# Graph attention on one core: edge groups written out, ScalarE's table reads moved ahead of a wait, VectorE's messages and additions in turn

### What is the reference?

```python
def _gat_layer(x, src, dst, W, b, a, Wr):
    xl = (x @ W + b).reshape(-1, H, F)
    s = jax.nn.leaky_relu(xl[dst] + xl[src], SLOPE)
    logits = jnp.einsum('ehf,hf->eh', s, a)
    m = jax.ops.segment_max(logits, dst, num_segments=N)
    ex = jnp.exp(logits - m[dst])
    denom = jax.ops.segment_sum(ex, dst, num_segments=N)
    alpha = ex / denom[dst]
    out = jax.ops.segment_sum(xl[src] * alpha[:, :, None], dst, num_segments=N)
    out = out + (x @ Wr)[:, None, :]
    return jax.nn.elu(out).mean(axis=1)
...
for l in range(3):
    h = _gat_layer(h, src, dst, W[l], b[l], attn[l], Wr[l])
x = _layernorm(x + h)
x = _layernorm(x + relations(x))   # segment_sum over dst of x[src] @ weight[edge_type]
```

### What does the change do?

The bodies of an edge pass are written out for all 26 times 16 steps on SyncE, TensorE, ScalarE and VectorE, in place of a first, a looped and a last body; the loop over the layers stays. ScalarE reads the table values for the tiles of step i + 2 ahead of its wait for z. VectorE reads the message's places at the start of its step and takes messages and additions in turn, one slot of each.

```diff
--- before.py
+++ after.py
@@ -740,13 +740,9 @@
 
         def steps(eng, l, step):
 
-            for i in range(RING):
-                step(0, i, l)
-            with eng.Fori(1, BODIES - 1) as n:
+            for n in range(BODIES):
                 for i in range(RING):
                     step(n, i, l)
-            for i in range(RING):
-                step(BODIES - 1, i, l)
             for i in range(ADD):
                 step(BODIES, i, l)
 
@@ -818,13 +814,9 @@
                     if i % PER == PER - 1:
                         load_masks(n, i, isinstance(n, int) and n == 0 and i < 2 * PER)
 
-                for i in range(RING):
-                    loads(0, i)
-                with sp.Fori(1, BODIES - 1) as n:
+                for n in range(BODIES):
                     for i in range(RING):
                         loads(n, i)
-                for i in range(RING):
-                    loads(BODIES - 1, i)
 
         @block.gpsimd
         def _(pool):
@@ -1032,11 +1024,13 @@
                 keep(PAIRS - 2, 1, False)
                 keep(PAIRS - 1, 0, False)
 
-                def copy_tiles(n, i, l):
+                def look_up(n, i):
 
                     first = n * (RING * GROUP) + i * GROUP
-                    last = count_of(act, e, "need", first + (GROUP - 1), TILE_GROUPS)
-                    ats = places(mybir.EngineType.Activation, first, GROUP)
+                    return count_of(act, e, "need", first + (GROUP - 1), TILE_GROUPS), places(mybir.EngineType.Activation, first, GROUP)
+
+                def copy_tiles(n, i, l, last, ats):
+
                     act.wait_ge(landed, l * TILE_GROUPS + last)
                     act.sem_inc(k["begun"], 1)
                     for s in range(GROUP):
@@ -1074,6 +1068,8 @@
                         nc.scalar.activation(msg[:, j % 2, :, :, D],
                                              weight[:, j // PER % 2, :].rearrange("p (h s) -> p s h", h=HEADS)[:, part * GROUP:part * GROUP + GROUP, :],
                                              ACT.Copy).then_inc(p_ready, 1)
+                    if stage(n, i, -2):
+                        last, ats = look_up(n, i + 2)
                     if stage(n, i, 0):
 
                         act.wait_ge(z_ready, g + 1)
@@ -1081,12 +1077,12 @@
                             act.wait_ge(logits_ready, g - 1)
                         nc.scalar.activation(zl[:, i % 2, :], ps_z[i % 2], ACT.Copy, scale=0.2).then_inc(z02_ready, 1)
                     if stage(n, i, -2):
-                        copy_tiles(n, i + 2, l)
+                        copy_tiles(n, i + 2, l, last, ats)
                     if stage(n, i, -1):
                         turned_hot(n, i + 1, l)
 
-                copy_tiles(0, 0, l)
-                copy_tiles(0, 1, l)
+                copy_tiles(0, 0, l, *look_up(0, 0))
+                copy_tiles(0, 1, l, *look_up(0, 1))
                 turned_hot(0, 0, l)
                 steps(act, l, step)
                 act.wait_ge(elu_in, l + 1)
@@ -1162,21 +1158,27 @@
                         dve.wait_ge(z02_ready, g + 1)
                         nc.vector.tensor_tensor(zl[:, i % 2, :], ps_z[i % 2], zl[:, i % 2, :], ALU.max).then_inc(zl_ready, 1)
 
-                    def message():
-
+                    if stage(n, i, MESSAGE):
                         j = (i - MESSAGE) % RING
+                        ats = places(mybir.EngineType.DVE, n * (RING * GROUP) + (i - MESSAGE) * GROUP, GROUP)
+
+                    def weights():
+
                         b = l * BATCHES + batch_of(n, i - MESSAGE)
-                        ats = places(mybir.EngineType.DVE, n * (RING * GROUP) + (i - MESSAGE) * GROUP, GROUP)
                         if j % PER == 0:
                             dve.wait_ge(exp_done, b + 1)
                             nc.vector.tensor_copy(w_dve, weight[:, j // PER % 2, :]).then_inc(weight_kept, 1)
                         dve.wait_ge(weight_kept, b + 1)
-                        p = w_dve.rearrange("p (h s) -> p s h", h=HEADS)[:, j % PER * GROUP:j % PER * GROUP + GROUP, :]
-                        dve.wait_ge(p_ready, g - (MESSAGE - 1))
-                        for s in range(GROUP):
-                            last = nc.vector.tensor_tensor(msg[:, j % 2, s, :, 0:D], tiles[:, bass.ds(ats[s], 1), :].rearrange("p a (h f) -> p (a h) f", h=HEADS),
-                                                           p[:, s, :].unsqueeze(2).to_broadcast([P, HEADS, D]), ALU.mult)
-                        last.then_inc(msg_ready, 1)
+
+                    def message(s):
+
+                        p = w_dve.rearrange("p (h s) -> p s h", h=HEADS)[:, j % PER * GROUP + s, :]
+                        if s == 0:
+                            dve.wait_ge(p_ready, g - (MESSAGE - 1))
+                        done = nc.vector.tensor_tensor(msg[:, j % 2, s, :, 0:D], tiles[:, bass.ds(ats[s], 1), :].rearrange("p a (h f) -> p (a h) f", h=HEADS),
+                                                       p.unsqueeze(2).to_broadcast([P, HEADS, D]), ALU.mult)
+                        if s == GROUP - 1:
+                            done.then_inc(msg_ready, 1)
 
                     def scan_ahead():
 
@@ -1267,6 +1269,7 @@
                     scans = i % PER == ROWS_AT % PER and stage(n, i, ROWS_AT)
                     chains = i % PER == CHAIN_AT % PER and stage(n, i, CHAIN_AT)
                     peaks = i % PER == REST_AT % PER and stage(n, i, REST_AT)
+                    messages = stage(n, i, MESSAGE)
                     if sums and (i - ADD) % PER == 0:
                         shrink_acc()
                     if scans:
@@ -1275,6 +1278,9 @@
                         take_rows()
                     if peaks:
                         take_cols()
+                    if messages:
+                        weights()
+                        message(0)
                     if sums:
                         add(0)
                     if scans:
@@ -1283,20 +1289,24 @@
                         carry()
                     if peaks:
                         peak_left()
-                    if stage(n, i, MESSAGE):
-                        message()
+                    if messages:
+                        message(1)
                     if sums:
                         add(1)
                     if chains:
                         give_sides()
                     if peaks:
                         peak_right()
+                    if messages:
+                        message(2)
                     if sums:
                         add(2)
                     if chains:
                         give_fall()
                     if peaks:
                         under_peak()
+                    if messages:
+                        message(3)
                     if sums:
                         add(3)
                     if stage(n, i, 0):
```

### What does the profiler show before the change?

One profiled execution on the slowest core, in us unless ns is written; L12 is line 12 of the kernel. 1 busy time (PEld: TensorE's weight loads), 2 busy tenths in 40 slices (PEclk: granted clock), 3 DMA queues, 4 the chain that ended last, 5 costly groups with the idle time before them and its releaser, 6 DMA issues. The chain is left out here.

```text
span 9265.3 us, 232290 instructions
## 1 busy us (share of the span) xinstructions
PE 6460.0 (70%) x46814; PEld 5358.8 (58%) x46815; DVE 5751.8 (62%) x19515; ACT 3025.3 (33%) x10154; POOL 5929.2 (64%) x6281
## 2 busy tenths in 40 slices
PE   5788888888678888888867888888883434444443
PEld 2677777777267777777726777777771333333333
DVE  2577777777367777777736777777776333333334
ACT  1444444444244444444424444444442100000000
POOL 0777777775077777767507777776650577777775
PEclk5899999999599999999959999999996655555555
DMA  2334443333044443333304444433333311111111
GB/s 80 107 108 110 109 109 105 106 106 93 27 108 108 109 110 107 106 105 106 91 28 109 109 109 110 108 106 104 105 89 132 129 26 26 26 26 26 26 27 33
DMA packets 1048806, 802.56 MB, mean 87 GB/s; under 512 B 235924, under 2 KB 934628, under 8 KB 1047768
## 3 DMA queue, kind: packets, MB, share of 16 engines
q1 hardware_dynamic: 831300, 428.69, 15.9%
q0 software_dynamic: 200704, 360.13, 15.8%
q10 hardware_dynamic: 15764, 4.80, 0.2%
HBM read 713.71 MB, written 79.13 MB: 86 GB/s over the span
## 5 line engine op out<-in xcount | busy, mean ns | idle before, releaser
L855 POOL DMA_INDIRECT ring<-table,index x4692 | 4437.6, 946 | 2345.7 <-issue 1315.2
L1494 POOL DMA_INDIRECT rows<-rel_table,index x1564 | 1475.7, 944 | 622.5 <-issue 370.3
L1159 DVE TENSOR_TENSOR acc<-acc,bank 128x130 f32 x4992 | 1416.7, 284 | 429.6 <-issue 193.8
L1579 PE MATMUL bank<-rows,hot_r 128*128 x3328 | 816.7, 427 | 1151.0 <-POOLq L1484 1102.7
L1043 ACT ACTIVATE xs<-ring 128x128 f32 x4992 | 1140.5, 297 | 1356.6 <-issue 1136.5
L949 PE MATMUL bank<-msg,ring 128*128 128x130 f32 x9984 | 1455.9, 287 | 87.8 <-DVE acc L1159 82.2
L1579 PEld LDWEIGHTS bank<-rows,hot_r 128*128 128x128 f32 x3328 | 740.6, 327 | 1227.8 <-issue 1227.8
L932 PE MATMUL bank<-zl,slide 128*32 128x128 f32 x9984 | 1350.1, 279 | 0.0
L919 PE MATMUL bank<-hotT,xlw 128*128 128x128 f32 x9984 | 1343.6, 278 | 0.0
L949 PEld LDWEIGHTS bank<-msg,ring 128*128 128x128 f32 x9984 | 1248.0, 194 | 134.3 <-DVE acc L1159 126.2
L1177 DVE TENSOR_TENSOR msg<-ring,bank 128x128 f32<-128x128 f32 x4992 | 1103.7, 283 | 274.3 <-issue 134.9
(11 more groups left out here) (207 smaller groups left out, 4201.0 us busy)
## 6 DMA issues: line engine op xcount, KB each, us to landing
xlw<-table SPq DMA_DIRECT2D x4992, 64.0 KB
ring<-table,index POOLq DMA_INDIRECT x4692
rel_table<-prod SPq DMA_DIRECT2D x98, 512.0 KB, 3.4
rows<-rel_table,index POOLq DMA_INDIRECT x1564
table<-xl SPq DMA_DIRECT2D x147, 128.0 KB, 1.8
mask_in<-masks SPq DMA_DIRECT2D x624, 24.1 KB
link_in<-chains SPq DMA_DIRECT2D x312, 0.5 KB
masks<-mask SPq DMA_DIRECT2D x1, 2509.0 KB
```

What stands on the lines that cost most here:

```text
L855: nc.gpsimd.indirect_dma_start(tiles[:, q % RING * GROUP + s, :], None, table, bass.IndirectOffsetOnAxis(ap=index[:, q * GROUP + s:q * GRO ...
L1159: nc.vector.tensor_tensor(a, a, ps_s[s // 2][:, s % 2, :, :].rearrange("p h f -> p (h f)"), ALU.add).then_inc(acc_done, 1)
L1494: nc.gpsimd.indirect_dma_start(rows[:, q % RING * GROUP + s, :], None, rel_table, bass.IndirectOffsetOnAxis(ap=index[:, q * GROUP + s:q * ...
L1579: done = nc.tensor.matmul(ps_s[i % 4][:, s, :], hot[:, i, s, :], rows[:, bass.ds(ats[s], 1), :].rearrange("p a f -> p (a f)"), start=True, ...
```

### How fast was the old version?

| | |
|---|---|
| Time, median of 3 (us) | 9271.42 (9268.21 to 9273.28) |
| The profiled execution: time, span (us) | 9267.15, 9265.3 |
| Mean granted TensorE clock | 0.836 |
| Busy: TensorE, VectorE, ScalarE, GpSimd (us) | 6460.0, 5751.8, 3025.3, 5929.2 |
| Busy from 3000 to 3200 us: TensorE, VectorE, ScalarE, GpSimd (us) | 164.32, 151.70, 90.25, 151.22 |
| Leaky ReLU steps from 3400 to 4600 us | 243 |
| Gathers of node rows (L855): count, mean ns, idle before (us) | 4692, 946, 2345.7 |
| VectorE's additions (L1159) held by issue, 2600 to 4600 us | 65.2 us, 23 times, longest 3.1 |
| Packets and MB of the instruction queue q14 | 985, 8.07 |

### What was predicted before the run?

GpSimd's gathers were taken to cap the gain: 72 us per layer plus 5 to 10 us from the drain, 80 us per layer, 240 us over three layers, giving 9,035 us, range 8,980 to 9,150.

### Did it help?

Change in run time: -2.9%.

The kernel takes 8,995.6 us (median of 4, 8,995.2 to 8,999.9) where the kernel before took 9,270.0 us (median of 4); the ratio is 0.9705, 95% interval 0.9688 to 0.9721. That is 274 us less. The forecast of 9,035 us lies 39 us above it, inside its range.

What follows compares the result with a forecast made beforehand.

Steps and rivals of the forecast that it cites:

- The reads fit into the idle time: ScalarE ahead of its wait for z: it idles 1.54 us, so five table reads fit and 1.04 us leaves the circle.
- GpSimd caps the gain: Edge pass: 1,564 gathers per layer at about 1.25 us need 1,953 us whatever the others do, so 72 us can go.
- The drain behind the last gather: End of each edge pass: a faster drain of some 11 steps gives 5 to 10 us per layer.
- What a step would cost without the cap: Edge-pass step: about 4.5 us against 4.94 us, TensorE setting the pace; freed steps worth about 183 us per layer.
- Written-out code: Loop turns of an edge pass: writing out removes VectorE's loss of about 2.8 us per 16 steps, 0.18 us per step.
- The way to the other side: Fetching code about 24 times as long stalls TensorE or VectorE 0.4 us per step: near 9,400 us; slower: 0.10.
- VectorE's messages and additions in turn: VectorE in each step: alternation hides waits between dependent additions and holds back message(3) a little; counted as nothing.

### Why was the prediction right?

The measured time is 8,995.6 us against 9,270.0 us before, 274 us less. The forecast was 9,035 us (8,980 to 9,150), 39 us above it.

**The main cause.** In each of 1,248 steps ScalarE and TensorE wait for each other in a circle: ScalarE takes z out of TensorE's bank, copies four tiles and takes out the turned one-hots, and only then does TensorE make the next z. In this circle ScalarE read five table values into registers, 1.04 us in which nothing else of the circle went on. Moving these reads ahead of the wait alone, with the loops and VectorE's order as they were, brought the kernel to 8,982.5 us, all of the gain and 13 us more. Only a part of the freed time reached the kernel's time, because GpSimd's gathers then set the pace: with three gathers of each group in place of four the change is worth 1,170 us (9,253.8 to 8,083.9 us) and not 274.

**The reads fit into the idle time: right.** The prediction saw 1.54 us of idle time ahead of the evacuation of z and put 1.04 us of reads into it. With three gathers of four, where hardly a gather is waited for, the changed kernel has 33.0 us of idle time ahead of its copies in all, where the kernel before had 1,356.6 us, and ScalarE's idle time ahead of the evacuation ends on TensorE in 273 of 275 cases (2600 to 3700 us): the reads have gone into time that was idle in any case. A plain step there takes 3.54 us, against 4.67 us before.

**GpSimd caps the gain: right, and the step that made the number.** The prediction took 1,564 gathers of a layer at about 1.25 us, 1,953 us, as the floor of a pass, and so let 72 us per layer go (2,024 less 1,953 is 71). Measured from first to last gather of the second layer: 2,022.6 us before, 1,956.7 us after, 66 us less, with 160 or 161 gathers in every 200 us to the end. The test: with three gathers in place of four, the kernel after drops by 912 us, to 8,083.9 us, and the kernel before by 16 us, to 9,253.8 us. The section "Issuing engine by pattern" of the Trainium skill's page "DMA: Bandwidth & Descriptors" names GpSimd as the engine that issues indirect transfers; by that row the gathers cannot be dealt out to idle queues, and the cap stands as long as they are indirect. The trace has all of them on GpSimd, 0.94 us each; no run tried another engine.

**The drain behind the last gather: mis-sized, for a wrong reason, and the largest miss in the sum.** The drain is the time from the last gather to the end of the pass. The prediction gave 5 to 10 us per layer to a faster drain of some 11 steps. It was 23 us (82.7 to 60.1 us), and the steps of it did not get faster: VectorE had 76 additions left, 19 steps at 4.35 us, and now has 56, 14 steps at 4.29 us. Only 11 leaky ReLUs were left behind the last gather before, but a step's additions come nine steps after its ReLU. So the second pass ended at 4,660.4 us and not at 4,636 us, as stated ahead of the prediction. Before, the steps lagged behind the gathers, up to the point at which GpSimd had to wait for a free place in the ring, and this backlog was worked off after the last gather. When GpSimd binds, that backlog is gone and what is left is the depth of the pipeline. With the passes written out alone GpSimd's gathers took 1,959.5 us, nearly their floor, and the drain stayed at 82.4 us. With 66 us from the gathers and 23 us from the drain a layer gives 89 us, not 80: three layers give 266 us where the forecast had 240.

**What a step would cost without the cap: too high, hidden by the cap.** The prediction expected 4.5 us, 0.44 us less than before, worth 183 us per layer. With three gathers of four a step takes 4.0 us (50 in 200 us), TensorE being busy 197.27 of these 200 us, and the change is worth 1,170 us over 1,248 steps, 0.94 us each. TensorE's own work was known (busy 4.1 us per step), and the 0.4 us on top was a guess at waits that are gone once ScalarE is ahead. It did not matter: 183 us and the measured 390 us per layer both lie far above what the cap lets through.

**Written-out code: rightly not added to the rest.** The prediction saw VectorE lose about 2.8 us at each turn of the loop. Writing the passes out alone brings 190 us (9,079.7 us); on top of the reads it brings nothing (8,983.8 against 8,982.5 us). With the reads moved and the loops kept, ScalarE stands still for 2.54 us at one turn, and in the next step its copies find data that has landed meanwhile. GpSimd, which sets the pace there, goes on through the hold, so the hold is paid back. The section "Instruction fetch mechanics" of the Trainium skill's page "Runtime: NRT & Kernel Launch" says that a taken branch out of the current pages must wait for a fetch and that straight code is fetched ahead. The traces agree: 23 holds of 65.2 us in all at VectorE's additions before (2600 to 4600 us), 12 of 3.5 us in the kernel after (2550 to 4450 us), and with the reads moved and the loops kept, instruction queue q14 moved five packets in the ten us about each of three holds that follow one another, and at most three in each ten us between them.

**The way to the other side did not come.** The prediction feared that fetching 24 times as much code stalls the engines. It gave a slower kernel a chance of 0.10. The instruction queues moved 8.94 MB before (8.07 and 0.87) and 12.82 MB after (6.09 and 6.73), 1.4 times as much and not 24 times, which fits a loop whose code is fetched again at its turns, and the waits of the kernel after show no hold of that kind. With the reads moved, the written-out kernel takes as long as the one with loops.

**VectorE's messages and additions in turn: counted as nothing, cost about 12 us.** On the kernel before this order changes nothing that can be measured (9,273.6 beside 9,267.6 us). On top of the other two parts it costs about 12 us (8,995.6 against 8,983.8 us), which is near the limit of what these runs can tell apart. It removes waits between dependent additions, but VectorE was beside the path. In the profiled executions, 18 us apart, 11 us lie in gathers that were busy longer in sum (4,443.1 against 4,432.5 us) and 7 us in the drains. Whether VectorE's order is what lengthens gathers is open: on the kernel before it did not (4,436.3 against 4,437.6 us).

### What carries over to other kernels?

Ask first which engine would set the pace once the one at hand is freed, and cap the gain with it: count of its instructions times their period, from first to last. Then ask what is still queued behind its last instruction, because a backlog that disappears is a gain of its own (69 of 270 us here). Several parts that each free the same circle do not add up (here 288 us for the moved reads alone and 190 us for the written-out passes alone, 284 us together), so try them one at a time and keep the cheapest; here that was the move of the reads, with neither written-out code nor a new order on VectorE. And where an engine waits for data anyway, try its register reads in front of that wait.

### What did the runs show that was not expected?

With one gather of four left out, TensorE was busy 197.27 of 200 us with all semaphores between four engines in place, at 4.0 us a step, and 912 us came off the kernel after.

With the passes written out alone, GpSimd's second pass of gathers was within 3 us of that in the kernel after (1,959.5 against 1,956.7 us), and the kernel still took 84 us more: most of that lay in drains that had kept their 82 us.

Two kernels that differ only in the order of VectorE's instructions differ in the gathers' busy time by 10.6 us in 4,692 gathers (4,443.1 against 4,432.5 us), with the median unchanged at 944 ns. The same order on the kernel before shows no such difference, so the cause stays open.
